# Softplus in two halves on ScalarE, another order of the early loads, constants awaited at their first use, and new places for all side work

## The diff under test

Five parts:

- `se` and `sl` become two halves each (`se0`, `se1`, `sl0`, `sl1`), each over two chunks; `sr` and `sd` of a chunk wait for their half.
- The early loads are issued in another order: FiLM rows and `xa` first, then x (`xt0`), then W1 with `x1_0`, then W2; at rows 0, 2, 3, 4 of C in place of 0, 1, 2, 4.
- In the closing phase the four engines no longer wait for all constants at its start. TensorE waits at its first `wo2`, VectorE in its first `argmax`; ScalarE and GpSimd do not wait.
- All entries of `AT` and `TAIL` are new.
- PSUM banks of the closing phase (`BANKS_AT`) are assigned anew.

```diff
-EARLY_LOADS_AT = (0, 1, 2, 4)
+EARLY_LOADS_AT = (0, 2, 3, 4)
-    vabs=4, vrelu=4, vexp=1, w1=1, rest=4, vln=1, vsum=4, dt=4, u=4,
+    vabs=4, vrelu=4, vexp=2, w1=2, rest=4, vln=2, vsum=4, dt=4, u=4,
...
 # AT, last block, entries of the early steps
-        pe=dict(ca0=0, yt0=0, cb0=1, yt1=2, cc0=3, efo0=4, yt2=6, efo1=7, iv0=8, yt3=8, op0=9, op1=9, op2=10, op3=11,
+        pe=dict(ca0=0, yt0=1, cb0=1, yt1=1, efo0=3, cc0=4, yt2=5, yt3=6, efo1=7, op0=8, op1=9, iv0=10, op2=12,
-        dve=dict(ca0=0, cb0=2, cc0=5, efo0=7, efo1=9, la0=10, ls0=13, la1=13, ls1=15, ca1=15, esA0=15, efo2=17,
+        dve=dict(ca0=0, cb0=2, efo0=6, cc0=7, efo1=8, esA0=8, la0=11, ls0=13, la1=14, ls1=15, efo2=15, efo3=17,
-        pool=dict(mask=2, y2=2, y3=5, ext0=6, rs1=16, edA0=17, ext1=18, edA1=20, rs2=40, eb0=41, eb1=45),
+        pool=dict(mask=0, y2=3, y3=5, ext0=7, edA0=11, rs1=14, ext1=19, edA1=21, eb0=29, eb1=31, rs2=52),
...
-            elif name == "se":
-                need(act, "vabs", i, C)
-                act.activation(small, small, ACT.Exp, scale=-1.0).then_inc(S["vexp"], 1)
-                need(act, "vexp", i, 1)
+            elif name[:2] == "se":
+                half = slice(2 * c, 2 * c + 2)
+                need(act, "vabs", i, 2 * c + 2)
+                act.activation(small[:, half], small[:, half], ACT.Exp, scale=-1.0).then_inc(S["vexp"], 1)
+                need(act, "vexp", i, c + 1)
                 need(act, "bx", i - 2, C * NS)
-                act.activation(uT[par], small, ACT.Copy, scale=-1.0, bias=-1.0).then_inc(S["w1"], 1)
-            elif name == "sl":
-                need(act, "rest", i, C)
-                act.activation(uT[par], uT[par], ACT.Ln, scale=-1.0).then_inc(S["vln"], 1)
+                act.activation(uT[par][:, half], small[:, half], ACT.Copy, scale=-1.0, bias=-1.0)\
+                    .then_inc(S["w1"], 1)
+            elif name[:2] == "sl":
+                half = slice(2 * c, 2 * c + 2)
+                need(act, "rest", i, 2 * c + 2)
+                act.activation(uT[par][:, half], uT[par][:, half], ACT.Ln, scale=-1.0).then_inc(S["vln"], 1)
...
             def load_early(part):
                 if part == 0:
-                    need_all(sp, ("scan", NB - 2, C * NS), ("su_a", NB - 2, C * NS // 2), ("su_p", NB - 2, C * NS // 2),
-                             ("bx", NB - 2, C * NS))
-                    sp.dma_start(sh.w1, i_["w1"]).then_inc(sh.w1e_ld, 16)
-                elif part == 1:
                     need_all(sp, ("in_mm", NB - 1, 8), ("xp_mm", NB - 1, 1), ("dt_mm", NB - 1, C), ("st_xa", 0, 32))
                     sp.dma_start(sh.fo0, wf_d[0:P, 2 * D:MOD]).then_inc(sh.w3_ld, 16)
...
-                elif part == 2:
+                elif part == 1:
                     need_all(sp, ("nsum", NB - 2, C * NS), ("st_xin", 0, 16), ("st_x1", 0, 16))
                     sp.dma_start(sh.xt0, xin_d[:, 0:G, :]).then_inc(ld_y[0], 16)
+                elif part == 2:
+                    need_all(sp, ("scan", NB - 2, C * NS), ("su_a", NB - 2, C * NS // 2), ("su_p", NB - 2, C * NS // 2),
+                             ("bx", NB - 2, C * NS))
+                    sp.dma_start(sh.w1, i_["w1"]).then_inc(sh.w1e_ld, 16)
                     sp.dma_start(sh.x1_0, x1_d[:, 0:G, :]).then_inc(ld_x1[0], 16)
...
                 elif name == "wo2":
                     need(pe, "tanh", i, 1)
+                    if i == 0:
+                        pe.wait_ge(consts, N_CONST)
...
                     need(dve, "ties", i, 1)
+                    if i == 0:
+                        dve.wait_ge(consts, N_CONST)
...
-            pe.wait_ge(consts, N_CONST)
-            act.wait_ge(consts, N_CONST)
-            dve.wait_ge(consts, N_CONST)
-            pool.wait_ge(consts, N_CONST)
```

More of the change, by code:

```diff
@@ L99 @@
 FRONT = (["xc0", "xc1", "xc2", "xc3", "z0", "z1", "z2", "z3", "si", "xp", "bt", "dt0", "dt1", "dt2", "dt3",
-          "sj", "se", "sr0", "sr1", "sr2", "sr3", "sl", "sd0", "sd1", "sd2", "sd3", "sp0", "sp1", "sp2", "sp3", "uT0", "uT1", "uT2", "uT3"])
+          "sj", "se0", "se1", "sr0", "sr1", "sr2", "sr3", "sl0", "sl1", "sd0", "sd1", "sd2", "sd3", "sp0", "sp1", "sp2", "sp3", "uT0", "uT1", "uT2", "uT3"])
 BACK = (["y2", "y3", "yt0", "yt1", "yt2", "yt3", "op0", "op1", "op2", "op3", "kk", "la0", "la1", "ls0", "ls1", "mask", "rs1", "x1",
@@ L114 @@
     act=["xc0", "xc1", "xc2", "xc3", "si", "xp", "bt", "dt0", "dt1", "dt2", "dt3", "z0", "z1", "z2", "z3", "sj",
-         "se", "sl", "uT0", "uT1", "uT2", "uT3"],
+         "se0", "se1", "sl0", "sl1", "uT0", "uT1", "uT2", "uT3"],
     dve=["xc0", "xc1", "xc2", "xc3", "sr0", "sr1", "sr2", "sr3", "sd0", "sd1", "sd2", "sd3"],
@@ L121 @@
     dict(
[L122 to L127, removed]
+        pe=dict(xc0=1, xc1=2, xc2=2, xc3=6, z0=12, z1=13, z2=18, z3=20, xp=22, dt0=24, dt1=29, dt2=31, bt=40, dt3=42,
+                uT0=51, uT1=54, uT2=60, uT3=61),
@@ L128 @@
+        act=dict(xc0=4, xc1=5, xc2=5, xc3=14, z0=16, z1=20, z2=23, si=24, z3=24, sj=24, xp=26, dt0=32, dt1=34,
+                 dt2=34, se0=37, dt3=46, se1=47, sl0=49, sl1=49, bt=51, uT0=59, uT1=61, uT2=63, uT3=63),
+        dve=dict(xc0=2, xc1=5, xc2=11, xc3=12, sr0=37, sr1=42, sr2=47, sr3=48, sd0=49, sd1=49, sd2=52, sd3=56),
+        pool=dict(sp0=50, sp1=51, sp2=55, sp3=57),
     ),
     dict(
[L130 to L143, removed]
@@ L144 @@
-        pool=dict(mask=3, y2=4, y3=8, rs1=14, sp0=45, sp1=49, rs2=49, sp2=52, sp3=62),
+        pe=dict(yt0=0, xc0=1, xc1=3, yt1=4, xc2=6, xc3=6, z0=8, yt2=10, yt3=10, op0=11, op1=12, op2=12, op3=12,
+                z1=13, kk=15, x1T=16, qq=17, sca0=18, scb0=19, scc0=20, scd0=21, z2=22, z3=23, xp=24, sca1=27,
+                dt0=27, scb1=27, scc1=27, scd1=27, dt1=29, dt2=30, dt3=31, at0=35, sca2=36, scb2=36, scc2=36,
+                scd2=36, bt=39, at1=43, sca3=44, scb3=45, scc3=46, scd3=46, uT0=52, at2=52, uT1=53, uT2=54, at3=55,
+                xa=56, film0=57, film1=58, uT3=60, film2=62, film3=63),
@@ new lines @@
+        act=dict(yt0=2, y2=3, xc0=4, xc1=4, y3=5, yt1=7, xc2=9, xc3=11, z0=12, yt2=13, yt3=13, si=17, z1=18, x1=19,
+                 kk=19, x1T=19, qq=20, z2=26, sm0=26, z3=27, sj=28, xp=29, dg0=30, dt0=31, dt1=32, dt2=34, sm1=34,
+                 se0=38, dt3=39, se1=40, sm2=41, dg1=44, at0=45, sl0=49, bt=49, sl1=50, dg2=50, at1=51, sm3=56,
+                 uT0=56, uT1=57, at2=57, dg3=58, uT2=58, at3=58, xa=59, uT3=62),
+        dve=dict(xc0=4, xc1=5, xc2=8, xc3=9, la0=12, ls0=13, la1=14, ls1=14, tka0=22, tra0=22, tkb0=23, trb0=23,
+                 tkc0=23, trc0=24, tkd0=24, trd0=25, sm0=26, tka1=29, tra1=29, tkb1=30, trb1=31, tkc1=32, trc1=34,
+                 tkd1=34, trd1=35, sm1=36, tka2=38, tra2=38, tkb2=39, trb2=40, tkc2=41, trc2=41, tkd2=41, sr0=41,
+                 trd2=43, sm2=45, sr1=45, sr2=46, sr3=46, sd0=46, sd1=46, tka3=47, sd2=47, tra3=47, tkb3=48, trb3=49,
+                 tkc3=50, trc3=51, tkd3=52, trd3=52, sm3=53, sd3=59, film0=59, film1=60, film2=62, film3=63),
@@ L145 @@
+        pool=dict(mask=2, y2=5, y3=7, rs1=14, rs2=29, sp0=46, sp1=51, sp2=54, sp3=61),
     ),
     dict(
[L147 to L151, removed]
-                film3=62),
@@ L153 @@
[L153 to L162, removed]
@@ L163 @@
-        pool=dict(mask=0, y2=2, y3=9, rs1=12, sp0=47, sp1=49, rs2=50, sp2=52, sp3=63),
+        pe=dict(yt0=0, ca0=0, cb0=1, cc0=1, xc0=4, xc1=4, yt1=5, xc2=7, iv0=8, xc3=8, z0=9, yt2=10, yt3=10, op0=11,
+                op1=11, op2=11, op3=11, z1=12, ca1=12, z2=13, cb1=14, kk=15, x1T=16, cc1=17, qq=17, sca0=18, z3=18,
+                scb0=19, scc0=20, scd0=20, iv1=22, xp=25, dt0=26, sca1=27, scb1=28, scc1=29, scd1=29, dt1=30, dt2=30,
+                at0=33, dt3=35, sca2=36, scb2=36, scc2=36, scd2=36, bt=36, at1=41, sca3=44, scb3=45, scc3=45,
+                scd3=45, uT0=46, at2=47, uT1=51, uT2=54, at3=56, xa=57, film0=59, film1=60, uT3=61, film2=61,
+                film3=62),
@@ new lines @@
+        act=dict(yt0=5, y2=5, y3=6, xc0=6, xc1=7, yt1=9, xc2=11, iv0=12, xc3=12, z0=13, yt2=13, yt3=13, si=16, z1=17,
+                 z2=17, x1=18, kk=18, x1T=19, qq=21, z3=24, sj=25, iv1=25, sm0=26, xp=28, dg0=31, dt0=33, dt1=34,
+                 sm1=34, at0=34, dt2=34, se0=36, dt3=37, bt=39, sm2=40, se1=42, dg1=43, sl0=44, dg2=45, at1=49,
+                 sl1=52, uT0=53, uT1=55, sm3=56, at2=56, dg3=59, uT2=59, at3=59, xa=59, uT3=63),
+        dve=dict(ca0=0, cb0=3, cc0=3, xc0=6, xc1=6, xc2=7, xc3=9, la0=10, la1=13, ls0=14, ls1=14, ca1=14, cb1=15,
+                 cc1=18, tka0=22, tra0=23, tkb0=24, trb0=24, tkc0=24, trc0=24, tkd0=25, trd0=26, sm0=27, tka1=31,
+                 tra1=31, tkb1=32, trb1=33, tkc1=33, trc1=34, tkd1=35, trd1=35, sm1=35, sr0=37, tka2=37, tra2=38,
+                 tkb2=38, trb2=38, tkc2=39, trc2=39, sr1=39, tkd2=39, trd2=42, sm2=44, sd0=44, sr2=45, tka3=46,
+                 sr3=46, tra3=47, sd1=47, tkb3=48, trb3=48, tkc3=49, sd2=50, trc3=50, tkd3=51, trd3=52, sm3=53,
```

(50 more changed lines are left out.)

## What the kernel has to compute

```python
dt = softplus(x_proj_dt @ dt_proj_w.T + dt_proj_b)        # 512 channels; feeds the scan
h[n] = exp(dt * A[n]) * h[n] + dt * u * B[n]              # 16 states, scanned over the tokens
y = sum_n(h[n] * C[n]) + u * D
x1 = layernorm(x + out_proj(y * silu(z)))
...                                                       # attention over ctx, top 32 of 128
y = s4d(layernorm_film_in(x1)) * gamma + beta             # FiLM out: "FiLM rows" are its weights
x2 = layernorm(x1 + y) ; x2 = x2 + gelu(x2 @ W1 + b1) @ W2
...                                                       # argmax of 9 experts, then a last layernorm
```

## Where the time went without the edit

| | before |
|---|---|
| median of 3 runs | 981.91 us (976.29 to 982.29) |
| profiled execution, its own time | 977.34 us |
| span of its slowest core (core 0) | 975.2 us |
| spans of the other cores | 959.3 to 974.1 us |
| mean granted TensorE clock, core 0 | 0.923 |
| scans, first and last start | 88.1 and 692.5 us |
| W1 and W2, 1,024 KB each, median from issue to landing | 8.7 us |

### Its profile

How to read it: one execution, slowest core, us unless ns; L and a number is a source line. 1 busy time by engine, 2 the same in 40 slices (tenths; PEclk the granted TensorE clock), 3 DMA queues, 4 the chain that set the end, 5 groups by cost and what they waited for, 6 DMA issues and landing times. The chain is left out here.

```text
span 975.2 us, 14763 instructions; the slowest of 8 cores (959.3 to 975.2 us)
## 1 busy us (share of the span) xinstructions
PE 842.7 (86%) x4638; PEld 582.5 (60%) x4638; DVE 736.2 (75%) x1803; ACT 642.6 (66%) x1223; POOL 556.3 (57%) x630
## 2 busy tenths in 40 slices
PE   2845998769999679999778889999899999999994
PEld 0313777657856557666666667678554656645763
DVE  7858975798787998759999558899553688365564
ACT  5668779988996977689977838698215554124231
POOL 1004785999675598758679569488535302234332
PEclk9875999889996889999978989999999999999997
...
GB/s 200 14 78 65 46 84 80 99 66 109 44 109 106 44 44 119 44 63 108 86 46 44 222 117 89 34 116 65 53 153 0 1 1 1 11 1 12 12 12 43
DMA packets 23353, 64.43 MB, mean 66 GB/s; under 512 B 4391, under 2 KB 5864, under 8 KB 22764
## 3 DMA queue, kind: packets, MB, share of 16 engines
...
...
## 5 line engine op out<-in xcount | busy, mean ns | idle before, releaser
L1833 POOL TENSOR_TENSOR arena<-arena 128x512 f32<-128x512 f32 x256 | 335.8, 1323 | 92.5 <-DVE arena L1777 77.2
L1777 DVE TENSOR_TENSOR_SCAN arena<-arena,psum 128x512 f32<-128x512 f32 x256 | 301.8, 1205 | 50.4 <-ACT arena L1727 25.0
L1656 PE MATMUL psum<-arena 128*128 128x128 f32 x1024 | 174.7, 298 | 37.4 <-ACT arena L1717 19.2
L1656 PEld LDWEIGHTS psum<-arena 128*128 128x128 f32 x1024 | 130.8, 153 | 93.6 <-issue 48.8
L1727 ACT ACTIVATE arena<-arena 128x508 f32<-128x508 f32 x256 | 176.2, 715 | 3.2 <-DVE arena L1777 3.1
L1717 ACT ACTIVATE arena<-arena 128x256 f32<-128x256 f32 x384 | 166.3, 500 | 15.2 <-PE psum L1656 13.6
L1677 PE MATMUL psum<-arena 128*128 128x128 f32 x1024 | 167.3, 290 | 0.0
L1677 PEld LDWEIGHTS psum<-arena 128*128 128x128 f32 x1024 | 132.7, 152 | 1.6 <-issue 1.6
L1840 POOL TENSOR_TENSOR arena<-arena 128x256 f32<-128x256 f32 x128 | 84.5, 661 | 9.9 <-PE psum L1656 9.9
L2424 POOL TENSOR_SCALAR arena<-arena 128x2 f32<-128x2 f32 x38 | 9.0, 237 | 120.5 <-DVE arena L2298 119.6
L1002 PE MATMUL psum<-arena 128*128 128x512 f32 x64 | 36.4, 705 | 20.1 <-DMA arena<-in_vec_dram 12.0
...
## 6 DMA issues: line engine op xcount, KB each, us to landing
...
```

What stands on the lines that cost most here:

```text
L1656: mm = pe.transpose(bx_slot(i, u)[:, b * L:(b + 1) * L], su[:, at, b, u % 2], ident)
L1777: dve.tensor_tensor_scan(ring[:, slot(i, u)], decays[:, (i * C * NS + u) % DECAYS], bx_slot(i, u), 0.0, ALU.mult, ALU.add).then_inc(S["sca ...
L1833: pool.tensor_tensor(h, h, Cb[:, rows_of(i, u) % PAIRS, state(u) % 2], ALU.mult).then_inc(S["hc"], 1)
```

## Timing with the edit

Faster: a run takes 1.5% less time than it did.

The changed kernel took 961.18 us (median of 4 runs, 959.53 to 967.63) where the kernel before took 979.38 us (median of 4, 976.29 to 982.29): ratio 0.9847, 95% interval 0.981 to 0.9884. It is faster by 1.2 to 1.9%, that is 11 to 19 us; 12 us were forecast off 981.91 us.

The account below looks back on a forecast made before the run. Limits alternate: VectorE full in mid scan blocks, TensorE in the closing phase, with gains left in handovers. Loads 6, constants 3 and softplus 3 sum to 12 us off 981.91: 970.0 us predicted, range 957 to 983.

Parts of the forecast that it names:

- The size forecast, 6 us: Start of the last block: with W1 behind x and FiLM rows freed from W1's wait, 6 us saved.
- 4 to 8 us sooner: Start of the last block: x should land about 4 to 8 us earlier with W1 issued behind it.
- the 8.7 us that its transfer takes: Start of the last block: W1 takes 8.7 us from issue to landing, shared with others.
- VectorE's wait for x: Start of the last block: VectorE idle 8.63 us at its first early FiLM product, all engines starving behind it.
- 3 us over four fronts: Softplus: one Ln of 1.91 us becomes two of about 1 us, decays pass between; mostly hidden, 3 us saved.
- some us either way: All engines' new places: they add some us to the time or take some off, outside the 12 us sum.
- The wait it named: Softplus: VectorE waited 8.5 us for the undivided Exp and Copy.
- Four more ScalarE instructions per front pair cost little: Softplus on ScalarE: halving adds four instructions per front pair, at little cost.
- about 3 us return, since TensorE is the limit from there on: Closing phase: TensorE waits 3.4 us for VectorE's constants; awaited later, about 3 us are saved.
- The way to the other side: Last block: x asked for one unit sooner, x1 behind W1 holds GpSimd; with new waits, about 990 us.

## Afterwards

### Why the prediction came out as it did

The gain has two causes of about the same size. One is the order of the early loads: W1 (1,024 KB of weights for a step well after) and its wait for the last scan of the block before no longer stand ahead of the rows that the start of the last block needs: the FiLM rows and x. With them moved, the first 16 scans of that block take 37.4 us in the changed kernel, for 45.4 with the old order put back. The other is the halved softplus together with the places made for it, less what other new places give back: it took blocks 0 to 2 from 448.6 to 440.5 us.

The prediction put the first cause first and gave it 6 us. With this part alone added to the kernel before, the first 16 scans of the last block took 38.2 us for 44.4 and the whole kernel 0.82% less (ratio 0.9918, 0.9861 to 0.9974). Taken out of the changed kernel, these scans took 45.4 us for 37.4 and the ratio to before rose from 0.9847 to 0.9922. The times put the loads at 7 to 8 us, with an interval of several us; the scans put them at 6.2 and 8.0, less 1.1 in the rest of that block both times, so at 5.1 and 6.9. The size forecast, 6 us, is right within what can be told. All the rest of the change is 0.78% (0.45 to 1.12), 7.7 us. The effect on x was as forecast, 4 to 8 us sooner: with the loads alone it landed 7.4 us earlier, at 556.4 us for 563.8.

Two things in that step were seen by half. The prediction priced W1 by the 8.7 us that its transfer takes, but W1 had landed after 5.7 us, at 544.2, before x was issued at 547.02. x waited behind a crowd: SyncE had issued nothing for 13.5 us while it waited for W1's buffer to come free, and then 11 transfers of 4,098 KB in 10 us; with the new order 3 of 1,408 KB stand there. W1's own bytes are 38% of the difference. Whether its bytes or its wait counted more was not parted. And on four of the eight cores TensorE stopped first, 3.73 to 5.64 us for the FiLM operand, and the scans with it; the prediction had only VectorE's wait for x.

Softplus by halves was given 3 us over four fronts, as a part that stands by itself. This is the step that failed. Alone in the old places the halves made the kernel 0.5% slower (1.0025 to 1.0073); the new places without the halves, with the undivided steps fitted in, left blocks 0 to 2 at 453.2 us, no better than the 448.6 of before; both together brought them to 440.5. So the two are worth 8 us as a pair, and neither helped by itself. (Each was tried with softplus's own steps moved and all others left; places made anew for undivided softplus were not tried.) The prediction took the places for noise, "some us either way", and priced the halves by waits from the old schedule. The wait it named hardly fell: VectorE's for the Copy went from 8.5 to 8.1 us. What fell is VectorE's idle time where it is otherwise full, from 7.8 to 3.6 us in the second half of block 1 (means of the eight cores); with the undivided steps fitted in it was 8.4. Which single places bring this was not parted.

At the first front, where nothing else is placed around softplus, the halves do act by themselves: the first scan starts at 86.6 to 88.7 us in the four profiled kernels with halves and at 88.5 to 89.9 in the four without, about 1.8 us sooner in the mean. That is near the noise, as two kernels with the same front lie 1.7 us apart (87.0 and 88.7). This was not in the sum as such; it is part of the 3 us.

"Four more ScalarE instructions per front pair cost little" overlooked the table loads. Each front has three more activations, 12 in all, and in this kernel every change between Exp and Ln comes with a load of the activation table; where decays (Exp) run between the two halves of Ln, as in two of the four fronts, each half pays its own switch and another back: the trace has 36 loads of 1,283 ns for 32, and ScalarE is 8.3 us busier. With the halves added to the kernel before, VectorE's wait for Ln rose from 2.0 to 6.8 us. The Trainium skill, "ScalarE: Activation LUTs", section "What ACT_TABLE_LOAD costs", gives the load the same 1,283 ns but adds a drain of about 1,380 ns to every switch. The traces here do not show the drain. In the changed kernel, core 0, ScalarE's timeline:

```profile
478.00 1.29 ACT L1720 ACTIVATE arena<-arena 128x256 f32<-128x256 f32 x3
479.31 1.28 ACT L1226 ACT_TABLE_LOAD   x1
480.61 1.06 ACT L1226 ACTIVATE arena<-arena 128x1024 f32<-128x1024 f32 x1
481.68 1.28 ACT L1730 ACT_TABLE_LOAD   x1
```

Ln (L1226) follows its load after 0.02 us, and the load follows the work before it as closely, as does the load for the next decay (L1730), so a switch costs 1.3 us here, and the four extra ones 5.1 us.

The constants at the start of the closing phase were given 3 us of TensorE's 3.4 us wait. Half of that wait was not for them. Before, core 0, timeline:

```profile
701.46 0.29 POOL L2470 CAST arena<-arena 128x128 bf16<-128x128 f32 x1 [6.42 <-POOLq L360]
701.60 0.48 DVE L2412 MEMSET arena<- 1x512 f32 x1 [2.85 <-PEq L360]
...
702.93 3.44 PE L1106 MATMUL psum<-arena 128*128 128x512 f32 x4 [3.40 <-DVE arena L2414]
```

and after, core 4:

```profile
679.75 0.29 POOL L2474 CAST arena<-arena 128x128 bf16<-128x128 f32 x1 [2.65 <-POOLq L360]
679.76 1.10 PE L1106 MATMUL psum<-arena 128*128 128x512 f32 x2 [1.95 <-PEq L360]
```

L360 is a barrier of all engines, which both kernels have. TensorE started 1.47 us behind GpSimd (702.93 less 701.46) and now starts with it: 1.5 us won. The remaining 1.95 us belong to the barrier. Of the 1.5 us nothing reached the end. One run shows why: the changed kernel with the old places put back in the last block and the closing phase, whose closing phase differs from that of the kernel before only in where it waits for the constants. Its core 5, and for comparison the same later matmul before, core 0:

```profile
684.06 2.65 PE L1106 MATMUL psum<-arena 128*128 128x512 f32 x4 [1.96 <-PEq L360]
701.75 1.61 PE L2142 MATMUL psum<-arena 128*128 128x512 f32 x2 [3.27 <-DMA arena<-xa_scratch]
```

```profile
719.13 1.70 PE L2139 MATMUL psum<-arena 128*128 128x512 f32 x2 [1.96 <-DMA arena<-xa_scratch]
```

On every core TensorE starts 1.45 us sooner behind the last scan (7.78 us for 9.23). But the FiLM product, 16 to 18 us later, reads `xa` rows that a DMA brings. It waits for them 1.55 to 3.27 us on all eight cores, where before five cores waited not at all and the others 0.30 to 1.96. On the cores shown it comes 17.69 us behind the first matmul, for 16.20: the gain is spent there. The closing phase took 280.4 us for 279.0. In the changed kernel, whose new orders bring TensorE there sooner still, this wait is 2.5 to 6.8 us, and the phase again took 280.4. So the step "about 3 us return, since TensorE is the limit from there on" failed as well: 1.5 us were free, and the load behind them took them.

The way to the other side that the prediction named did occur, in small: x1 behind W1 made GpSimd wait 4.33 us in the changed kernel and 6.12 with the loads alone. It did not outweigh the gain.

What was left out is the cost of new places where the change has no other business. With the old places put back in the last block and the closing phase alone, the last block's scans behind the 16th took 105.5 us for 109.4, so the new places cost 4 us there; 1.7 of them they had brought in the 16 scans ahead, and the whole kernel measured the same (960.0 to 961.2 us, beside 959.5 to 967.6).

The total came out near the forecast partly by luck. The loads were sized well (6 us for 5.1 to 8). The 3 us for softplus stand against about 10 in the front and blocks 0 to 2, which need the new places too; the 3 us for the constants came to nothing; and losses of 6.4 us in the last block and the closing phase were not in the sum.
